# A thirteen-stage decoder on one core: convolutions partly on TensorE, constant products in attention ramps, mask work and weight centring moved

### What is the reference?

```python
# L1_attn: a state space block, both directions; conv_w and conv_b_w are (256, 1, 4)
xz = x @ in_proj_w.T                        # 512 columns: xin (256), res (256)
u0 = silu(causal_depthwise_conv(xin, conv_w) + conv_b)     # 4 taps
u1 = silu(causal_depthwise_conv(u0, conv_b_w) + conv_b_b)
y = ssm(u0, ...) + ssm(u1, reverse) ; out = (y * silu(res)) @ out_proj_w.T

# L1_xattn: 16 heads of depth 8, q from x, k and v from the context
logits = q k^T / sqrt(8) + mask * -1e9      # mask: floats (4, 1, 256, 256)

# L2_xattn: the same shape, with a boolean mask
bias = distance_scale * log1p(d) + parity_strength * parity - exp(-localization_length) * d
logits = (q k^T + bias) / sqrt(8), where the mask is false: the lowest value
# q and k, v here come from [x, sym] and [context, sym], sym = (position % 2) * Wsym
out = softmax(logits) v @ wo
```

### What does the change do?

- **L1_attn:** `L1_attn_in` and both convolution blocks become one block. The first channel half's convolutions are made by TensorE: for d = 0, four weight tiles `folded` (in_proj times a tap's row, made by VectorE from the new packed `conv_rows`) times x, shifted by 0 to 3 tokens, summed in PSUM; for d = 1, four diagonal tiles `turned_taps`, made by ScalarE, times u[0]. ScalarE takes the Silu with the bias from PSUM. The last channel half keeps VectorE's chains. `select` is written between the gates and the second taps; GpSimd's centring comes behind its memsets.
- **attention8, all four users:** in each ramp step TensorE makes two (masked) or one (unmasked) products of the identity with 256 columns of x into out_bank, which later values overwrite.
- **L1_xattn:** the scalings leave the projections. ScalarE makes them in the core, behind the roundings of k and q: mask of the first sequence, maskT of all, and, behind the first preloads, mask of the other three; VectorE's maxima wait for them. VectorE clears `v_heads` at the start of the stream, GpSimd writes the ones.
- **L2_xattn:** ScalarE widens both masks ahead of its evacuations, GpSimd adds the bias to maskT, VectorE adds it to mask behind all its evacuations. keepT is fetched ahead of keep.
- **Both:** GpSimd centres wo at the end of the core, behind its last split of maxima.

```diff
@@ attention8, TensorE's order @@
                 if p + LEAD < NP:
                     scores(p + LEAD)
+                if p < 0:
+                    for _ in range(2 if masked else 1):
+                        nc.tensor.matmul(out_bank[:, 0:S], K.w("ident"), K.x[:, 0:S], start=True, stop=True)
@@ attention8, ScalarE @@
+        def scale_mask(act, b):
+            act.wait_ge(mask_in, 16)
+            mb = mask[:, 2 * b:2 * b + 2, :]
+            nc.scalar.activation(mb, mb, ACT.Copy, scale=factor).then_inc(mask_scaled, 1)
+
+        def round_masks(act):
+            if raw:
+                scale_mask(act, 0)
+                act.wait_ge(maskT_in, 16)
+                for b in range(B):
+                    nc.scalar.activation(flat_mask(b), flat_mask(b), ACT.Copy, scale=factor).then_inc(maskT_scaled, 1)
+            for b in range(B):
+                if raw:
+                    act.wait_ge(maskT_scaled, b + 1)
+                nc.scalar.activation(mask_parts[:, 0, b], flat_mask(b), ACT.Copy).then_inc(mask_rounded, 1)
...
                 preload(0)
                 preload(1)
+                for b in range(1, B if raw else 1):
+                    scale_mask(act, b)
@@ attention8, GpSimd and VectorE @@
+            if pool_last:
+                pool_last(pool)
...
+                    if raw and u % (2 * SPB) == 0:
+                        dve.wait_ge(mask_scaled, b + 1)
@@ L1_attn, the new block, TensorE @@
+                    def taps(weight, src):
+                        for h in range(2):
+                            for back in range(D_CONV):
+                                done = nc.tensor.matmul(by_two(tap_banks[h][:])[:, :, back:], weight[:, D_CONV - 1 - back],
+                                                        by_two(src[:, half(h)])[:, :, 0:S - back], start=(back == 0),
+                                                        stop=(back == D_CONV - 1), skip_group_check=True)
+                            done.then_inc(conv_done, 1)
...
+                    pe.wait_ge(folded_ready, 1)
+                    taps(folded, x)
+                    for c in range(DC):
+                        for h in range(2):
+                            nc.tensor.matmul(gate_banks[2 * c + h][:], W("in_proj")[:, (DC + c) * P:(DC + c + 1) * P],
+                                             x[:, half(h)], start=True, stop=True).then_inc(gate_done, 1)
+                    pe.wait_ge(u_done, 2)
+                    pe.wait_ge(taps_ready, D_CONV)
+                    taps(turned_taps, u[0][:, first])
@@ L1_attn, the new block, the end of ScalarE's order @@
+                    from_taps(0)
+                    from_vector(0)
+                    for c in range(DC):
+                        for h in range(2):
+                            act.wait_ge(gate_done, 2 * c + h + 1)
+                            nc.scalar.activation(gate[:, c, half(h)], gate_banks[2 * c + h][:], ACT.Silu)
+                    nc.scalar.activation(select[:], W("every32").unsqueeze(2).to_broadcast([P, 2 * D_STATE, P]), ACT.Copy)
+                    from_taps(1)
+                    from_vector(1)
@@ L1_attn, the new block, VectorE @@
+                    for j in range(D_CONV):
+                        done = nc.vector.tensor_tensor(folded[:, j], W("in_proj")[:, first * P:(first + 1) * P],
+                                                       W("conv_rows")[:, j * P:(j + 1) * P], ALU.mult)
+                    done.then_inc(folded_ready, 1)
...
+                    for d in range(2):
+                        src = (xin, u[0])[d][:, last]
+                        if d == 1:
+                            dve.wait_ge(u_done, 3)
@@ L1_xattn @@
-               dve_first=scale_mask, act_last=scale_maskT, on_pool=clear_and_centre, on_sync=fetch)
-        attention8(K, "L1_xattn_core", q[:, 0], k[:, 0], v, outT, mask, maskT)
+               dve_first=clear_values, on_pool=clear_buffers, on_sync=fetch)
+        attention8(K, "L1_xattn_core", q[:, 0], k[:, 0], v, outT, mask, maskT, raw=(-1e9, mask_in, maskT_in),
+                   pool_last=lambda pool: centre_wo(pool, W("wo")))
@@ L2_xattn @@
-               dve_first=make_masks, act_first=distance_slope, on_sync=fetch,
-               on_pool=lambda pool: centre_wo(pool, W("wo")), needs={0: [(sym_done, 1)]})
-        attention8(K, "L2_xattn_core", q[:, 0], k[:, 0], v, outT, mask, maskT)
+               dve_first=make_bias, dve_last=bias_mask, act_first=slope_and_widen, on_sync=fetch,
+               on_pool=bias_maskT, needs={0: [(sym_done, 1)]})
+        attention8(K, "L2_xattn_core", q[:, 0], k[:, 0], v, outT, mask, maskT,
+                   pool_last=lambda pool: centre_wo(pool, W("wo")))
```

More of the change, by code:

```diff
@@ L133, in leave, with stream @@
         self.reg = None
[L136 removed]
+def stream(K, tag, jobs, banks=8, dve_first=None, dve_last=None, act_first=None, act_last=None, on_pool=None, on_sync=None, needs=None, pe_last=None):
     nc = K.nc
@@ L574, in clear_head_buffers @@
     nc.gpsimd.memset(K.shiftsT[:], 0.0)
-    nc.gpsimd.memset(K.v_heads[:], 0.0).then_inc(cleared, 1)
     pool.wait_ge(cleared, 1)
@@ L579, in clear_head_buffers, with attention8 @@
         nc.gpsimd.memset(K.v_heads[:, :, j, :, at:at + DH8], 1.0)
-def attention8(K, tag, q, k, v, out, mask=None, maskT=None, regrouped=False):
+def attention8(K, tag, q, k, v, out, mask=None, maskT=None, regrouped=False, raw=None, pool_last=None):
     nc = K.nc
@@ L835, in _ @@
             if masked:
-                for b in range(B):
-                    nc.scalar.activation(mask_parts[:, 0, b], flat_mask(b), ACT.Copy).then_inc(mask_rounded, 1)
+                round_masks(act)
                 for b in range(B):
@@ L1235, in L1_attn @@
             skip = sb("skip", [P, 2, DC, P], prep)
-            jobs = []
-            for m in range(2 * DC):
-                for h in range(2):
-                    pairs = [(W("in_proj")[:, m * P:(m + 1) * P], halves(x)[h])]
-                    dst = (xin if m < DC else gate)[:, m % DC, h * HALF:(h + 1) * HALF]
-                    if m < DC:
-                        jobs.append(copy_job(K, "dve", P, HALF, pairs, dst))
-                    else:
-                        jobs.append(("act", P, [(0, HALF, pairs)],
-                                     lambda bank, dst=dst: nc.scalar.activation(dst, bank[:], ACT.Silu)))
@@ L1601, in fetch, with clear_buffers, clear_values @@
             sp.dma_start(mask[:], K.dram["mask_added"]).then_inc(mask_in, 16)
[L1602 removed]
+            sp.dma_start(maskT[:], K.dram["mask_addedT"]).then_inc(maskT_in, 16)
             K.fetch_next(sp)
         centre_wo, _ = weight_centring(K, stack, "L1_xattn", 1)
[L1607 to L1608 removed]
+        def clear_buffers(pool):
             clear_head_buffers(K, pool, cleared)
[L1611 to L1617 removed]
+        def clear_values(dve):
+            nc.vector.memset(K.v_heads[:], 0.0).then_inc(cleared, 1)
         group = lambda w, src: lambda g, h: [(W(w)[:, g * P:(g + 1) * P], halves(src)[h])]
@@ L1855, in make_masks, with widen_masks, slope_and_widen, bias_mask @@
                                                       op0=ALU.mult, op1=ALU.add))
-            chain.link(nc.vector.tensor_scalar(bf, bf, 1 / math.sqrt(DH8), None, ALU.mult))
-            dve.wait_ge(mask_in, 32)
-            for m, kept in ((maskT, keepT), (mask, keep)):
-                chain.link(nc.vector.tensor_scalar(m[:], kept[:], 1.0, -MASKED, ALU.subtract, ALU.mult))
-                for b in range(B):
-                    mb = m[:, 2 * b:2 * b + 2, :]
-                    nc.vector.tensor_tensor(mb, mb, bias[:], ALU.add)
+            nc.vector.tensor_scalar(bf, bf, 1 / math.sqrt(DH8), None, ALU.mult).then_inc(bias_ready, 1)
+        def widen_masks(act):
+            act.wait_ge(maskT_in, 16)
+            nc.scalar.activation(maskT[:], keepT[:], ACT.Copy, scale=-MASKED, bias=MASKED).then_inc(widenedT, 1)
+            act.wait_ge(mask_in, 16)
+            nc.scalar.activation(mask[:], keep[:], ACT.Copy, scale=-MASKED, bias=MASKED).then_inc(widened, 1)
+        def slope_and_widen(act):
+            distance_slope(act)
+            widen_masks(act)
+        def bias_mask(dve):
+            dve.wait_ge(bias_ready, 1)
+            dve.wait_ge(widened, 1)
+            for b in range(B):
+                mb = mask[:, 2 * b:2 * b + 2, :]
+                nc.vector.tensor_tensor(mb, mb, bias[:], ALU.add)
+        def bias_maskT(pool):
+            pool.wait_ge(bias_ready, 1)
+            pool.wait_ge(widenedT, 1)
+            for b in range(B):
+                mb = maskT[:, 2 * b:2 * b + 2, :]
+                nc.gpsimd.tensor_tensor(mb, mb, bias[:], ALU.add)
         def group(w, src):
```

125 lines of the change are left out of this document (70 added, 55 removed).

### What did one profiled run look like?

One profiled execution on the slowest core, in us unless ns is written; L12 is line 12 of the kernel. 1 busy time (PEld: TensorE's weight loads), 2 busy tenths in 40 slices (PEclk: granted clock), 3 DMA queues, 4 the chain that ended last, 5 costly groups with the idle time before them and its releaser, 6 DMA issues. The chain is left out here.

```text
span 1574.3 us, 21154 instructions
## 1 busy us (share of the span) xinstructions
PE 1212.7 (77%) x6990; PEld 609.5 (39%) x6990; DVE 983.2 (62%) x1986; ACT 885.3 (56%) x1825; POOL 555.6 (35%) x681
## 2 busy tenths in 40 slices
PE   8999647166666676987656998968968988979886
PEld 3575422022222233542212653433443434724552
DVE  3673455999999936732667645545537558628752
ACT  3674143599999935874224874144724745624643
POOL 1462014488888844100224114011102223504430
PEclk9999886599999987999878999986986999999998
DMA  4000000000000015101005300025015110000000
GB/s 150 2 2 1 22 9 0 1 0 0 1 0 0 0 51 154 32 19 56 0 0 185 64 2 18 0 58 115 1 56 139 23 56 1 2 1 0 1 1 13
DMA packets 44108, 48.75 MB, mean 31 GB/s; under 512 B 3808, under 2 KB 40800, under 8 KB 42848
## 3 DMA queue, kind: packets, MB, share of 16 engines
q1 hardware_dynamic: 40688, 45.83, 10.1%
q10 hardware_dynamic: 3312, 1.57, 0.3%
HBM read 34.28 MB, written 13.11 MB: 30 GB/s over the span
## 5 line engine op out<-in xcount | busy, mean ns | idle before, releaser
L1548 POOL TENSOR_TENSOR L_attn_z<-L_attn_state,L_attn_r 128x1024 f32<-128x1024 f32 x64 | 151.0, 2360 | 21.6 <-DVE L_attn_state L1534 14.8
L1534 DVE TENSOR_TENSOR_SCAN L_attn_state<-bank,L_attn_w 128x512 f32<-128x512 f32 x128 | 149.0, 1205 | 0.0
L1445 PE MATMUL bank<-L_attn_z,const 128*128 128x512 f32 x256 | 139.4, 673 | 0.2 <-POOL L_attn_z L1552 0.2
L950 DVE CUSTOM_DVE_ANT_0 L_xattn_core_logits<-bank,L_xattn_mask 128x256 f32<-128x256 f32 x256 | 98.6, 422 | 45.7 <-PE bank L722 33.5
L1429 PE MATMUL bank<-L_attn_rows,L_attn_select 128*128 128x512 bf16 x96 | 36.3, 435 | 79.6 <-ACT L_attn_C L1497 42.9
L1485 ACT ACTIVATE L_attn_r<-L_attn_after_dt,L_attn_half_guard,L_attn_A 128x512 f32<-128x512 f32 x128 | 96.5, 802 | 0.0
L1475 ACT ACTIVATE bank<-L_attn_dt,L_attn_A 128x510 f32<-128x510 f32 x128 | 86.4, 675 | 12.9 <-DVE L_attn_state L1534 12.9
L862 ACT ACTIVATE L_xattn_core_probs<-bank 128x512 f32<-128x512 f32 x132 | 71.6, 596 | 36.3 <-PE bank L765 24.9
L1552 POOL TENSOR_TENSOR L_attn_z<-L_attn_z,L_attn_C 128x1024 f32<-128x1024 f32 x32 | 75.8, 2370 | 23.3 <-ACT L_attn_C L1497 23.3
L1515 DVE TENSOR_TENSOR L_attn_w<-bank,L_attn_udt 128x1024 f32<-128x1024 f32 x64 | 78.2, 1222 | 5.3 <-PE bank L1429 1.6
L722 PE MATMUL bank<-L_xattn_core_rows 48*128 48x256 bf16 x384 | 61.0, 303 | 18.0 <-DVE L_xattn_core_top L950 11.6
(11 more groups left out here) (506 smaller groups left out, 3062.0 us busy)
## 6 DMA issues: line engine op xcount, KB each, us to landing
L_xattn_core_rows<-L_xattn_core_slots SPq DMA_DIRECT2D x48, 96.0 KB, 2.3
L_xattn_core_rows<-L_xattn_core_slots SPq DMA_DIRECT2D x12, 384.0 KB, 5.6
weights<-in_pack_L_ffn SPq DMA_DIRECT2D x2, 2118.5 KB, 8.4
L_xattn_core_slots<-L_xattn_core_k_parts SPq DMA_DIRECT2D x24, 128.0 KB, 2.1
weights<-in_pack_L_ffn SPq DMA_DIRECT2D x1, 2824.0 KB, 11.0
L_xattn_core_slots<-L_xattn_core_q_parts SPq DMA_DIRECT2D x9, 192.0 KB, 2.2
weights<-in_pack_L_xattn SPq DMA_DIRECT2D x1, 1539.5 KB, 7.0
weights<-in_pack_L_attn SPq DMA_DIRECT2D x2, 768.0 KB, 8.5
```

The lines of the kernel that those rows point to most:

```text
L950: last = nc.vector.tensor_tensor_reduce(logits[:, c], scores_bank[side][:, c * S:(c + 1) * S], mask[:, 2 * b + c, :], 1.0, MASKED, ALU.add ...
L1445: last = nc.tensor.matmul(y_bank[2 * c + half][:], ident, z[:, g % NS, c], start=False, stop=False, skip_group_check=True)
L1534: nc.vector.tensor_tensor_scan(state[:, g % NS, c, ::step], a_bank[c][:, ::step], w[:, g % 2, c, ::step], 0.0, ALU.mult, ALU.add).then_inc ...
L1548: nc.gpsimd.tensor_tensor(z[:, g % NS], state[:, g % NS], r[:, g % NS], ALU.mult).then_inc(z_done, 1)
```

### What were the times without the change?

| | |
|---|---|
| median of 3 runs | 1574.84 us (1573.39 to 1580.92) |
| the profiled execution | 1576.1 us, span 1574.3 us |
| mean granted TensorE clock | 0.894 |
| busy: TensorE, VectorE, ScalarE, GpSimd | 1212.7, 983.2, 885.3, 555.6 us |
| L1_attn up to the first x_proj product | 214.7 to 244.5 us |
| L1_xattn | from 584.1 us |
| L2_xattn | from 828.8 us |

### Did it help?

Run time went down by 1.1%.

| | before | after |
|---|---|---|
| median | 1576.84 us (1573.39 to 1580.92, 4 runs) | 1559.37 us (1556.27 to 1564.52, 4 runs) |
| ratio, with its 95% interval | | 0.9891 [0.9862, 0.9919] |
| the profiled execution | 1576.1 us, span 1574.3 | 1564.52 us, span 1562.6 |

The ratio of 0.9891 is 17.2 us of 1576.84. The two profiled executions are only 11.6 us apart, for that of after is the slowest of its four: what a stage takes moves by microseconds from one execution to the next, and where it does is the larger part of what follows.

What follows compares the result with a forecast made beforehand. VectorE was taken to bound the convolution stage, GpSimd's chain the start of L1_xattn's steady part. Terms 8.8 + 1.4 + 1.0 + 0.4 - 0.7 + 3.8 = 14.7 us gave 1561.4, 1560.1 for the median; range 1552 to 1568.

Steps and rivals of the forecast that it cites:

- Convolution block, 8.8: L1_attn: with half the convolutions on TensorE, the next block starts at about 235.7 instead of 244.5, 8.8 us gained.
- rival 4: Clock at half through the new convolution block: 18.0 us slower, 1592.8; chance 0.03.
- x_proj, 1.4: Products behind the convolution block: they start at full clock and take 6.9 us instead of 8.41, 1.4 us gained.
- dt products, 1.0: L1_attn behind x_proj: the clock's fall only moves; 1.0 us gained, ends 0 and 3.5.
- L1_xattn, 0.4: Core begins 3.1 us earlier, scalings delay the first rounding 2.7; 0.4 us gained, between -1.0 and +1.
- L2_xattn, -0.7: VectorE's sums on mask move behind the evacuations, ending at 843.3 instead of 842.6: 0.7 us lost, ends -1.2 and 0.
- Ramps, 3.8: Identity products in the four attention ramps may hold the clock: 3.8 us gained together, ends -2.7 and +9.7.
- the term of L3_xattn, 2.3: Ramp products in L3_xattn: half of the 4.5 us that full clock could gain there, taken as 2.3.
- Rival 1: Ramp products hold the clock everywhere, all upper prices: 20.6 us gained, 1554.2 (to 1551.7); chance 0.20.
- rival 2: Ramps give nothing and cost their lower price, dt products gain nothing: 7.2 us gained, 1567.6; chance 0.20.
- lower price: Ramps, if the clock falls all the same: 0.9 us shows in masked cores, 0.3 in each of three steps unmasked.
- rival 3: Convolution block not as laid out: port lock or ScalarE's order costs 3 to 5 us, about 1564 to 1570; chance 0.10.

Runs made afterwards that it cites:

- conv_only: The kernel before with only L1_attn as the change has it; 1569.33 us, ratio 0.9936.
- after_again: The changed kernel timed once more, on the same chip as its separate parts; 1561.02 us, ratio 0.9882.
- dtfill256: The changed kernel with an identity product of 128 rows and 256 columns ahead of each of the eight dt products; 1572.33 us, ratio 0.9967.
- ramps_only: The kernel before with only the identity products in the ramps added; 1569.90 us, ratio 0.9952.
- best: The changed kernel with L1_xattn's maskT scaled and rounded sequence by sequence, and L2_xattn as in the kernel before; 1557.71 us, ratio 0.9874.
- the interleaving: The changed kernel with ScalarE rounding each sequence's maskT right behind its scaling in L1_xattn; 1559.97 us, ratio 0.9880.
- ramp48: The changed kernel with its ramp products over 48 rows of the array instead of 128; 1563.43 us, ratio 0.9917.
- dtfill128: The changed kernel with an identity product of 128 rows and 128 columns ahead of each of the eight dt products; 1568.64 us, ratio 0.9950.

### Why was the prediction right, and where it was not?

The time (1560.1 against 1559.37 and 1561.02) came out well, and in part by luck. The change gained more than the 14.7 us of the sum, 17.2 and 18.6, but the kernel before, too, was slower in those comparisons (1576.84 and 1579.9) than the 1574.84 from which the sum starts. And its errors offset each other: in `conv_only` and `after_again` block, x_proj and dt products gained 6.5 and 6.6 us by the windows, some 4.6 less than the 11.2 laid out, and the ramps gained 7.6, 3.8 more than laid out.

- **Convolution block, 8.8:** right. At full clock it took 20.8 to 21.0 us against the 21.0 laid out. What had been priced only for the whole block, in rival 4, did occur for a part of it: with a mean of 0.61 over its first 8 us the block takes 24.1 (`after`, and `dtfill256` with 0.62).
- **x_proj, 1.4:** right in four of the nine profiled executions of the table; -0.4 in the other five.
- **dt products, 1.0, ends 0 and 3.5:** the step that failed. They took 11.1 to 13.8 us against 11.5: a gain of 0.4 at most, a loss of 1.9 to 2.3 in six of nine. "I see no reason for the clock to stay, only that its fall moves" was right; that the fall could move to an earlier place in these products, so that they lose, was left out of the bounds. A fall that moves has two signs.
- **L1_xattn, 0.4:** 0.6 to 1.4 at the same clock in the projections. The 2.7 us of scalings ahead of the first rounding showed as 2.6.
- **L2_xattn, -0.7:** between -0.7 and -0.2.
- By their times the masks are worth more than that: 3.5 us alone (0.3 to 6.8), and 18.6 with against 14.5 without. The first interval just leaves out the sum's -0.3; the other two overlap. The first turnings account for 0.7 (0.9 less 0.2), and no row that I found shows 3; whether it is there stays open.
- **Ramps, 3.8:** 7.6 by the time of `ramps_only`. Its stages say where, against those of before: L1_xattn 119.3 against 121.1 (1.8), L2_xattn 121.8 against 122.9 (1.1), L3_attn 114.0 against 114.7 (0.7), L3_xattn 119.4 against 123.5 (4.1). The mechanism was right; the term of L3_xattn, 2.3, was mis-sized. I halved 4.5 because scores of 48 rows had run at half clock while TensorE was busy. In fact, with the products of 128 rows ahead of them, the four quads took 12.0 us in all ten profiled kernels that have them, and 16.5 to 16.8 in the four that do not. (The profiled execution of `ramps_only` is the fastest of its twelve, so that the sum of these gains, 7.7, is rather high. Over all profiled kernels L3_attn took 112.2 to 114.7 us without and 112.5 to 115.7 with them, which is no gain, as forecast. L3_xattn took 123.5 to 124.2 without and 119.2 to 120.6 with them, but 122.8 in `after_again`, where it began at half clock and its first score came 3 us later.) Stages that nobody edited differ between these two groups as well: what lies behind L3_xattn took 303.6 to 304.0 us in the four kernels and 301.8 to 302.5 in nine of the ten (304.9 in `best`), and L2_ffn 80.3 to 81.7 against 81.3 to 82.8. The sum had no term for either. L1_xattn's fall in the wait for GpSimd came as predicted, in most of the executions.

Rival 1 (the clock held everywhere) was right for L3_xattn, and wrong for L1_xattn, for the dt products and, in five executions of ten, for L2_xattn (its four quads took 16.3 us in the other five). Of rival 2's lower price for the ramps, 0.6 of the 0.9 us was paid in L3_xattn's ramp each time and won back many times over; in L3_attn's ramp 1.5 to 2.4 us were paid in two kernels. Of rival 3, the time that VectorE lost beside GpSimd was some 0.6 us and ScalarE's order cost nothing. Rival 4's half clock came over part of one block, and cost 3 us.

### What carries over to other kernels?

A stage in which one engine works alone is the place to look: TensorE's idle 21.8 us took in half of the convolutions, and the plan by instruction durations, engine by engine, held within 0.2 us where the clock was full. Price a change of TensorE's clock with both signs and over several executions, since the same instructions took 40 or 46 us here. When stages of two traces are compared, look first whether they began at the same clock: full clock in the projections moved L1_xattn's first turning by 1.1 us, as much as the masks part or the interleaving did. Products that do nothing but keep the clock up paid only in front of a long stretch of few-row products and where TensorE had to wait anyway; set between the work itself, or longer than the wait, they cost more than they brought.

### What did the runs show of the hardware?

- Of two ramps that are alike but for the rows of their filling products (48 or 128), both with TensorE busy, one is followed by a granted clock of 0.52 and one by 1.00 over the next four quads (`ramp48`, `after_again`).
- 40 rows in place of 8 change nothing (12.28 us for both), and eight products of 128 rows between 8-row ones didn't keep the clock from falling (0.61 over that block in `dtfill128`).
- GpSimd's six small sums (1.79 us in the kernel before) took 4.54 us in `conv_only` and 5.21 in `after` beside VectorE's chain: those that began within one of its instructions ended behind it. The chain's other three instructions lost 0.07 us. Its tensor_scalar took 1.32 us instead of 0.81 where it began beside a memset of GpSimd (`conv_only`, 0.95 us from 215.62), and 0.81 beside the small sums (`after`): the sums were not what held it; that the memset was is not shown by itself.
